# A four-layer network: the first two layers and the first attention steps put into one instruction stream

## The chip, the cores and the metric

The kernel runs on one core of one Trainium2 chip. The metric is device time in microseconds (us) of one launch, from start to end. Engines are named as in the profile: PE (TensorE, the matrix multiplier; PEld is its weight load), DVE (VectorE), ACT (ScalarE), POOL (GpSimd), and SP (SyncE, which here only issues DMAs and waits). They run side by side, each through its own list of instructions in order, and meet only by semaphores.

## What is computed

The input x holds 8 batches of 128 tokens with 512 features. Four layers follow each other, each added to its input:

```python
x = x + L0(x)   # x W0' + 2 * sum over two chosen experts of gate_e * (x A_e') B_e'
x = x + L1(x)   # x W1' + 0.5 * (x A1[label of the batch]) B1'
x = x + L2(x)   # attention: 32 query heads, 8 key heads, 512 cached keys from a page table + 128 new ones
x = x + L3(x)   # x W3' + bias + 2 * (x A3[adapter of the batch]) B3[adapter of the batch]
```

In layer 0 the two experts are those with the highest logits `x Wr'` (5 is added for the batch's own language), gated by a softmax over the two. In layer 2, q and k are normalised and turned by the rotary embedding, and cached keys past the batch's length are masked. All is float32. Each factor of a product is split into a high part (rounded for the fast matmul format) and a low part (the rest), and `matmul3` issues three matmuls, high·high, high·low and low·high.

## The kernel before

**Three blocks.** `build` calls `layer0`, `lora_layer` (layer 1) and `attention` (layers 2 and 3) one after another. Each opens a block of its own with one instruction list for each engine; where a block ends all five engines meet at a barrier.

**Layer 0** loads its weights (544 columns for the router and the experts' A, 2048 for W0) and those of layer 1 (2048 for W1) in five pieces, issued by SP. ACT copies each piece to its high part (`high_part`, L270), DVE makes the low part of the first two (`low_part_of`, L406), POOL of the other three (L157). PE starts with `route` when the first piece of 1296 columns is split. A batch is: `route` (12 matmuls of 136 columns), a chain on DVE of one-column and eight-column operations that chooses the experts and makes their gates (`choose` and `gate`, L417 to L445, with one exponential on ACT between), `times_w` (12 matmuls of 512), a transpose of the gated products (`transpose_h`, L519), `times_b` (3 matmuls), and the addition to x (`add`, L456). Batches go through two sets of PSUM banks (`SP[u]`, `PP[u]`, `MT[u]`), and the middle ones are a loop (`over_batches`). Beside this DVE works out the angles of the rotary embedding (`find_angles` ahead of the first split, `reduce_angles` L383 to L390 behind it), ACT takes their sine and cosine (L286, L287), and POOL makes tables from them (L339, four operations over 1024 columns), then the row numbers of the cached keys (L350) and the split of layer 1's adapters (L151, L153).

**Layer 1** copies x of a batch, transposes it on PE (L760), splits it (L679, L719), multiplies by the adapter, W1 and the second adapter matrix, adds (L731), transposes the sum (L767), splits that (L693, L735), and SP stores it to DRAM as `x_parts` (L642), from which attention loads it once per step (L924). Beside it the eight pieces (640 columns) of the first head group's attention weights are loaded, copied (L704) and split (POOL, L157), and POOL gathers the cached keys of the first two steps (L567).

**Attention** is 64 steps (8 head groups by 8 batches). Step j's projections, key and query transposes (L1423, L1430, L1438) are made one step ahead of its scores; POOL normalises, splits one weight piece and gathers keys in every step. Each `score` (six matmuls of 320 columns) fills the one `score_bank`, so DVE's `mask_max` (L1243) must have read it before the next. `over_steps` writes the first steps out and loops over the rest. Layer 3 runs at the end.

## Time and profile before

| | before |
|---|---|
| median of 3 runs (lowest to highest) | 1306.7 us (1305.86 to 1308.8) |
| time of the profiled execution | 1310.35 us |
| its span, first to last instruction | 1307.8 us |
| PE busy over the span | 1246.4 us (95%) |
| PE busy in the first 160 us | 112.15 us, mean granted clock 0.90 |
| PE busy from 240 to 1240 us | 997.92 us, mean granted clock 1.00 |

The profiled execution spends 2.55 us outside its span. A granted clock of 1.00 is TensorE at 2.4 GHz and 0.50 is 1.2 GHz; a stretch between the two levels mixes both. A row of the timeline gives an instruction's start and its duration, and in brackets how long its engine was idle before it and what ended that.

### The profile page before, as it was taken

What the parts mean: (1) busy time and instruction counts of PE and PEld (TensorE: products, weight loads), DVE (VectorE), ACT (ScalarE), POOL (GpSimd) and SP (SyncE); (2) the same over time, 40 slices, a digit from 0 to 9 for tenths busy, and PEclk for the clock granted to TensorE, in tenths of its full rate; (3) what the DMA queues carried; (4) which work ended last, traced back from release to release, by engine and by line L of the source; (5) the groups of instructions that cost most, each with busy time, mean ns of one, the idle gap of its engine ahead of it and who ended that gap; (6) DMA issues with size and microseconds to landing.
All of it is one profiled execution on the core that took longest, in us unless ns stands there. A gap on an engine that the chain in (4) does not pass through costs nothing.

```text
span 1307.8 us, 28168 instructions
## 1 busy us (share of the span) xinstructions
PE 1246.4 (95%) x7360; PEld 1083.7 (83%) x7360; DVE 996.0 (76%) x2267; ACT 762.2 (58%) x2016; POOL 836.8 (64%) x1081
## 2 busy tenths in 40 slices
PE   2889599999999999999999999999999999999999
PEld 2678488888888888888888888888888888888877
DVE  5844377888888888888888888888888888878753
ACT  2225366666666666666666666666666666666641
POOL 3532376677777776677777776677777776676631
PEclk9889789999999999999999999999999999999999
DMA  6114332223232323222222222223332333222101
GB/s 208 47 53 157 124 94 88 73 85 92 92 86 85 92 92 85 78 85 88 92 86 88 89 92 85 77 86 88 92 92 81 89 92 91 71 87 69 54 9 57
DMA packets 51531, 113.60 MB, mean 87 GB/s; under 512 B 9770, under 2 KB 20402, under 8 KB 51506
## 3 DMA queue, kind: packets, MB, share of 16 engines
q1 hardware_dynamic: 36450, 75.10, 17.2%
q0 software_dynamic: 12288, 33.57, 10.2%
q10 hardware_dynamic: 2768, 4.62, 1.0%
q8 instruction: 13, 0.21, 0.1%
q14 instruction: 12, 0.10, 0.0%
HBM read 106.95 MB, written 6.30 MB: 87 GB/s over the span
## 4 chain that ended last, share of the span: by engine, by line
PE 86%; POOL 3%; DVE 2%; issue 2%; DMA 2%; ACT 1%; POOLq 0%; SPq 0%; ACTq 0%; DVEq 0%
PE SP L72 11%; PE SP L73 11%; PE SP L74 11%; PE PP L1463 10%; PE MB L72 6%; PE MB L74 6%; PE MB L73 6%; PE MA L74 5%; PE MA L72 5%; PE MA L73 5%; PE SP L1430 2%; PE SP L1423 2%; POOL KV L567 1%; DMA KV<-in_kv_cache,rows 1%; PE MB L1438 1%
## 5 line engine op out<-in xcount | busy, mean ns | idle before, releaser
L567 POOL DMA_INDIRECT KV<-in_kv_cache,rows x256 | 253.3, 989 | 112.5 <-issue 62.0
L1097 ACT ACTIVATE PH<-PP 128x512 fp32r<-128x512 f32 x320 | 190.5, 597 | 204.9 <-PE MA L74 104.9
L1007 POOL TENSOR_SCALAR S<-S,rinv 128x640 f32<-128x640 f32 x256 | 206.1, 805 | 130.9 <-DVE rinv L1258 129.9
L1243 DVE CUSTOM_DVE_ANT_0 S<-SP,mask 128x640 f32<-128x640 f32 x256 | 209.8, 820 | 49.2 <-PE SP L74 34.8
L1088 ACT ACTIVATE S<-S,nbias,rstd 128x640 f32<-128x640 f32 x256 | 234.8, 917 | 7.7 <-DVE nbias L1252 7.7
L1262 DVE TENSOR_TENSOR PL<-PP,PH 128x512 fp32r<-128x512 f32 x320 | 218.4, 683 | 21.5 <-ACT PH L1097 14.7
L1463 PEld LDWEIGHTS PP<-ident,S 128*128 128x128 f32 x1280 | 155.2, 140 | 34.9 <-DVE PL L1262 0.9
L1463 PE MATMUL PP<-ident,S 128*128 128x128 f32 x1280 | 181.3, 272 | 0.6 <-DVE PL L1262 0.6
L72 PE MATMUL SP<-KTP,QTP 128*128 128x320 f32 x512 | 168.8, 330 | 2.2 <-DVE mx L1243 1.6
L73 PE MATMUL SP<-KTP,QTP 128*128 128x320 f32 x512 | 158.4, 309 | 0.0
L74 PE MATMUL SP<-KTP,QTP 128*128 128x320 f32 x512 | 158.1, 309 | 0.0
L72 PE MATMUL SP<-WH,X 128*128 (+1 forms) x336 | 143.7, 428 | 8.1 <-DMA X<-x_parts 8.0
L1252 DVE SCALAR_TENSOR_TENSOR nbias<-mx,rstd 128x1 f32<-128x1 f32 x256 | 144.9, 566 | 2.5
L72 PE MATMUL MA<-PH,VH 128*128 128x512 f32 x320 | 141.8, 443 | 0.5 <-DVE PL L1262 0.4
L73 PE MATMUL SP<-WL,X 128*128 (+1 forms) x336 | 135.9, 404 | 0.0
L74 PE MATMUL SP<-WH,X 128*128 (+1 forms) x336 | 135.6, 404 | 0.0
L74 PE MATMUL MA<-PH,VL 128*128 128x512 f32 x320 | 126.4, 395 | 0.0
L73 PE MATMUL MA<-PL,VH 128*128 128x512 f32 x320 | 125.2, 391 | 0.0
L157 POOL TENSOR_TENSOR WL<-Wraw,WH 128x640 f32 (+1 forms) x66 | 102.8, 1558 | 27.0 <-ACT WH L704 17.1
L72 PE MATMUL MB<-WH,OH 128*128 (+1 forms) x256 | 106.1, 415 | 0.0
L72 PEld LDWEIGHTS SP<-KTP,QTP 128*128 128x128 f32 x512 | 96.8, 189 | 9.0 <-DVE mx L1243 2.8
L73 PEld LDWEIGHTS SP<-KTP,QTP 128*128 128x128 f32 x512 | 97.1, 190 | 5.3
(213 smaller groups left out, 2897.8 us busy)
## 6 DMA issues: line engine op xcount, KB each, us to landing
X<-x_parts SPq DMA_DIRECT2D x64, 512.0 KB, 4.0
Wraw<-in_W SPq DMA_DIRECT2D x66, 320.0 KB, 3.2
mask<-mask_rows SPq DMA_DIRECT2D x64, 128.0 KB, 3.3
KV<-in_kv_cache,rows POOLq DMA_INDIRECT x256
x_parts<-KTP SPq DMA_DIRECT2D x8, 512.0 KB, 3.3
S<-in_xT ACTq DMA_DIRECT2D x8, 256.0 KB, 2.9
resid<-in_x ACTq DMA_DIRECT2D x1, 2048.0 KB, 9.8
out<-resid SPq DMA_DIRECT2D x8, 256.0 KB, 2.0
```

Of the source, the lines that this page charges most:

```text
L72: pe.matmul(out, lhs[0], rhs[0], start=start, stop=False)
L73: pe.matmul(out, lhs[0], rhs[1], start=False, stop=False)
L74: return pe.matmul(out, lhs[1], rhs[0], start=False, stop=stop)
L157: return nc.gpsimd.tensor_tensor(lo, src, f32(hi), ALU.subtract)
L567: pool.indirect_dma_start(v["KV"][:, half, t, :], None, v["kv_cache"], bass.IndirectOffsetOnAxis(ap=v["rows"][:, half, t:t + 1], axis=0))\
L1007: pool.tensor_scalar(S[:, j.half, h, :], S[:, j.half, h, :], rinv[:, j.half, h:h + 1], 1.0, ALU.mult, ALU.mult).then_inc(probs, 1)
L1088: act.activation(s, s, ACT.Exp, bias=nbias[:, j.half, h:h + 1], scale=rstd[:, j.half, h:h + 1], accum_out=rsum[:, j.half, h:h + 1]).then_i ...
L1097: act.activation(P_parts(t)[0], pT_banks[t % 2], ACT.Copy).then_inc(p_high, 1)
L1243: dve.tensor_tensor_reduce(out=halves(S[:, j.half, h, :]), in0=halves(score_bank)[:, :, 0:NK // 2], in1=halves(mask[:, j.half, :]), scale=1.0,
L1252: dve.scalar_tensor_tensor(out=nbias[:, j.half, h:h + 1], in0=mx[:, j.half, h:h + 1], scalar=-1.0, in1=rstd[:, j.half, h:h + 1], op0=ALU.m ...
L1262: dve.tensor_tensor(P_parts(t)[1], pT_banks[t % 2], f32(P_parts(t)[0]), ALU.subtract).then_inc(p_split, 1)
L1463: last = pe.transpose(pT_banks[t % 2][:, h * T:(h + 1) * T], S[:, j.half, h, t * P:(t + 1) * P], ident[:, :])
```

## The change

The three functions become one, `program`, with one block. `over_batches` and its loop are gone: each engine runs eight written-out slots. Slot k holds layer 0 for batch k, the routing of batch k+1, half of W0 for batch k+1, layer 1 for batch k-1 and the transposes of layer 1's result for batch k-2. Projections of attention's step 0 stand in slot 6, its transposes in slot 7; its scores are mixed with what is left of layer 1's last batch and with the projections of step 1. `over_steps` starts at step 1. The layers share banks, one each: `route_bank`, `base_bank`, `h_bank`, `xT_bank`, `y_bank`. Weights of layers 0 and 1 are loaded and split in nine parts (544 columns and eight times 512); DVE splits the first five, POOL the last four. xT of the later batches and all stores go through SP's queue, among the weight pieces. The copies of x ahead of layer 1 and of its result behind it on ACT (L674, L689) are gone, since layer 1 reads and writes the rows of `resid`. The angles are found at the end of slots 0 and 1; sine and cosine are taken in slot 2; then POOL makes the tables.

```diff
-        layer0(nc, sem, locals())
-        lora_layer(nc, sem, locals(), "l1", W_BASE1 + WG)
-        attention(nc, sem, locals())
...
+        program(nc, sem, locals())
...
-def over_batches(eng, body):
-
-
-    half = B // 2
-    body(0, 0, 0)
-    body(1, 1, half)
-    with eng.Fori(1, half - 1) as m:
-        body(2 * m, 0, m)
-        body(2 * m + 1, 1, m + half)
-    body(B - 2, 0, half - 1)
-    body(B - 1, 1, B - 1)
...
+    route_bank, base_bank = SP[0][:, 0:AR], SP[0][:, DM:2 * DM]
+    h_bank, xT_bank, y_bank = PP[0][:, 0:T], PP[1][:, :], MA[:, :]
...
+                sp.wait_ge(yT_split, k + 1)
+                for part in range(2):
+                    last = sp.dma_start(x_parts[k, :, part, :], f32(yT_parts(k)[part]))
+                    last.then_inc(x_stored if k < B - 1 else last_x_stored, 16)
...
+            def beginning():
+                for i in range(KC + 1):
+                    load_part(i)
+                load_xT(1)
+                sp.dma_start(Braw, v["bcat0"].rearrange("k (a n) -> k a n", a=REP)).then_inc(b0_in, 16)
+                for i in range(KC + 1, 2 * KC + 1):
...
+                    load_part(i)
+                sp.wait_ge(ids_in, 16)
+                for b in range(B):
+                    a = sp.value_load(ids_i[0:1, b:b + 1], min_val=0, max_val=v["a1"].shape[0] - 1)
+                    sp.dma_start(adapters[:, b * KC * R1:(b + 1) * KC * R1],
+                                 v["a1"][bass.ds(a, 1), :, :].rearrange("a p n -> p (a n)")).then_inc(adapters_in, 16)
...
+                    if k + 2 < B:
+                        load_xT(k + 2)
+                    load_first_piece(k)
+                    if k >= 2:
+                        store_x(k - 2)
+                    if k == 3:
+                        sp.wait_ge(mask_made, 1)
+                        sp.dma_start(mask_rows, mask[0:B, 0, 0:L]).then_inc(mask_stored, 16)
...
+                load_x(Step(0, 2))
+                store_x(B - 2)
+                sp.wait_ge(w_split, 1)
+                load_piece(AHEAD)
+                load_x(Step(0, 3))
+                store_x(B - 1)
+                load_mask(Step(0, 2))
+
+            beginning()
...
+                for i in range(KC):
+                    pool.wait_ge(part_high, KC + 2 + i)
+                    v["low_part"](part_hi_lo[KC + 1 + i][1], part_hi_lo[KC + 1 + i][0], part_raw[KC + 1 + i])\
+                        .then_inc(rest_split, 1)
+                split_adapters()
+                split_first_piece(0)
...
+                find_key_rows()
+                split_first_piece(1)
+                make_tables()
+                split_first_piece(2)
...
+                for i in range(3, 6):
+                    split_first_piece(i)
+                k_rope_sums(Step(0, 0))
+                q_rope_sums(Step(0, 0))
+                split_first_piece(6)
+                norms(Step(0, 0))
+                split_first_piece(7)
+                pool.wait_ge(hT_done, B)
+                gather(pool, v, 1, 1, rows_copied, kv_loaded)
+                split_piece(NPIECE, 1)
+                step(Step(0, 0))
...
+            def slot(k):
+                high_h(k)
+                if k > 0:
+                    high_x1(k - 1)
+                if k + 1 < B:
+                    gate_weights(k + 1)
+                if k > 0:
+                    high_low(k - 1)
+                if k > 1:
+                    high_yT(k - 2)
+                if k + 2 < B:
+                    high_x(k + 2)
+                if k == 2:
+                    act.wait_ge(angles, 1)
+                    act.activation(sinv, red, ACT.Sin).then_inc(sines, 1)
+                    act.activation(cosv, redc, ACT.Sin).then_inc(sines, 1)
+                if k == 6:
+                    q_squares(Step(0, 0))
+                    kv(Step(0, 0))
+                if k == 7:
+                    act.wait_ge(base_done, B)
+                    kT(Step(0, 0))
+                high_first_piece(k)
+                if k == 7:
+                    qT(Step(0, 0))
+                    knT(Step(0, 0))
+
...
+                act.activation(B0_parts[0].rearrange("p (a n) -> p a n", a=REP), Braw, ACT.Copy).then_inc(b_high, 1)
+                gate_weights(0)
+                for i in range(KC + 1, 2 * KC + 1):
+                    high_part(i)
...
+                high_low(B - 1)
+                exp(first, 1)
+                high_yT(B - 2)
+                kv(second)
+                w_high_part(AHEAD, 2)
+                q_squares(second)
+                exp(first, 2)
+                exp(first, 3)
+                act.wait_ge(x_stored, 32 * (B - 1))
+                kT(second)
+                qT(second)
+                knT(second)
+                high_yT(B - 1)
+                act.wait_ge(last_x_stored, 32)
+                v_high_part(first)
...
+            def slot_step(k):
+                low_h(k)
+                if k > 0:
+                    low_x1(k - 1)
+                if k + 1 < B:
+                    choose(k + 1)
+                if k > 0:
+                    low_low(k - 1)
+                if k > 1:
+                    low_yT(k - 2)
+                if k + 1 < B:
+                    gate(k + 1)
+                if k == 6:
+                    dve.wait_ge(tabs_done, 4)
+                    q_rope_mults(Step(0, 0))
+                    k_rope_mults(Step(0, 0))
+                add(k)
+                if k + 2 < B:
+                    low_x(k + 2)
+                if k == 7:
+                    kT(Step(0, 0))
+                if k > 0:
+                    add1(k - 1)
+                if k == 0:
+                    find_angles()
+                if k == 1:
+                    reduce_angles()
+                    wrap_angles()
+                if k == 3:
+                    make_masks()
+                if k == 7:
+                    qT(Step(0, 0))
+                    k_norm(Step(0, 0))
+                    knT(Step(0, 0))
+
...
+                low_x(1)
+                dve.wait_ge(b_high, 1)
+                dve.tensor_tensor(B0_parts[1].rearrange("p (a n) -> p a n", a=REP), Braw,
+                                  f32(B0_parts[0]).rearrange("p (a n) -> p a n", a=REP), ALU.subtract).then_inc(b_split, 1)
+                gate(0)
+                find_selections()
+                for k in range(B):
...
+            def slot(k):
+                transpose_h(k)
+                if k > 0:
+                    transpose_x1(k - 1)
+                if k + 1 < B:
+                    route(k + 1)
+                times_w0(k, range(KC // 2, KC))
+                if k > 0:
+                    times_a1(k - 1)
+                if k > 1:
+                    transpose_y(k - 2)
+                if k == 6:
+                    for c in range(KC):
+                        q_project(Step(0, 0), c)
+                    kv_project(Step(0, 0))
+                if k == 7:
+                    k_transpose(Step(0, 0))
+                if k > 0:
+                    times_w1(k - 1, range(KC // 2))
+                times_b0(k)
+                if k == 7:
+                    q_transpose(Step(0, 0))
+                if k > 0:
+                    times_w1(k - 1, range(KC // 2, KC))
+                if k + 1 < B:
+                    times_w0(k + 1, range(KC // 2))
+                if k > 0:
+                    times_b1(k - 1)
+                if k == 7:
+                    kn_transpose(Step(0, 0))
+
+            def beginning():
+                route(0)
+                times_w0(0, range(KC // 2))
+                for k in range(B):
+                    slot(k)
+                first, second, third = (Step(0, n) for n in range(3))
+                q_project(second, 0)
+                q_project(second, 1)
+                pe.wait_ge(added, B)
+                score(first, 0)
+                transpose_x1(B - 1)
+                q_project(second, 2)
+                times_a1(B - 1)
+                score(first, 1)
+                transpose_y(B - 2)
+                kv_project(second)
+                q_project(second, 3)
+                score(first, 2)
+                times_w1(B - 1, range(KC // 2))
+                score(first, 3)
+                k_transpose(second)
+                times_w1(B - 1, range(KC // 2, KC))
+                times_b1(B - 1)
+                q_transpose(second)
+                kn_transpose(second)
+                transpose_y(B - 1)
+                q_project(third, 0)
+                q_project(third, 1)
+                pe.wait_ge(y_done, B)
+                pe.wait_ge(yT_split, B)
```

PE, before, where layer 0 ends and layer 1 begins (PH holds layer 0's B, QTP layer 1's A, MA and MB are banks; L519 is `transpose_h`, L760 the transposes of x):

```order
L519 MATMUL MB<-ident,KV 128x128 [waits l0_hT_split,l0_gated]
L72 MATMUL SP1<-PH,OH 128x512 [waits l0_hT_split]
L73 MATMUL SP1<-PL,OH 128x512
L74 MATMUL SP1<-PH,OL 128x512
L232 UNCONDITIONAL_BRANCH
L754 UNCONDITIONAL_BRANCH [waits barrier_Pool_Activation_PE_DVE_SP_release]
L760 MATMUL MA<-ident,S 128x128 [waits l1_x_copied]
```

PE, after, from slot 1 to slot 2 (MA is now the bank of layer 1's result, PH and PL its adapter; L1545 is `transpose_h` of layer 0's batch 2, L1557 the transposes for layer 1's batch 1):

```order
L74 MATMUL SP0<-WH,QTP 128x512
L72 MATMUL MA<-PH,OH 128x512 [waits l1_low_split]
L73 MATMUL MA<-PL,OH 128x512
L74 MATMUL MA<-PH,OL 128x512
L1545 MATMUL PP0<-ident,KV 128x128 [waits l1_low_split,l0_gated]
L1557 MATMUL PP1<-ident,resid 128x128 [waits l1_yT_split,l0_added]
```

The branches and the barrier are gone, and work of both layers alternates.

DVE, before, from the split of x for batch 0 to the first logits (S, roped and rt hold angles and tables):

```order
L411 TENSOR_TENSOR X<-S,X 128x512
L406 TENSOR_TENSOR WL<-tabs,WH 128x1296 x2
L383 SCALAR_TENSOR_TENSOR S<-S 128x512
L384 SCALAR_TENSOR_TENSOR S<-S 128x512
L385 SCALAR_TENSOR_TENSOR S<-S 128x512
L386 TENSOR_SCALAR roped<-S 128x512
L387 TENSOR_SCALAR S<-roped 128x512
L388 TENSOR_TENSOR roped<-roped,S 128x512
L389 TENSOR_SCALAR S<-S 128x512
L390 TENSOR_SCALAR roped<-roped 128x512
L411 TENSOR_TENSOR X<-S,X 128x512
```

DVE, after, from the end of slot 1 to the start of slot 2:

```order
L1187 TENSOR_TENSOR resid<-MA,resid 128x512
L1088 SCALAR_TENSOR_TENSOR S<-S 128x512
L1089 SCALAR_TENSOR_TENSOR S<-S 128x512
L1090 SCALAR_TENSOR_TENSOR S<-S 128x512
L1094 TENSOR_SCALAR roped<-S 128x512
L1095 TENSOR_SCALAR S<-roped 128x512
L1096 TENSOR_TENSOR roped<-roped,S 128x512
L1097 TENSOR_SCALAR S<-S 128x512
L1098 TENSOR_SCALAR roped<-roped 128x512
L1168 TENSOR_TENSOR OL<-PP,OH 128x128
L1178 TENSOR_TENSOR QTP<-PP,QTP 128x512
```

The eight operations on the angles left the way to the first logits and stand between two slots, ahead of the splits for slot 2 (L1168, L1178).

ACT, before, at attention's step 0 (L1056, L1057 and L1048 read step 1's projections, L1083 copies a weight piece, L1088 is the exponential of step 0's scores):

```order
L1083 ACTIVATE WH<-Wraw 128x640 [waits a_w_loaded]
L1088 ACTIVATE S,rsum<-S,nbias,rstd 128x640 [waits a_nbias]
L1056 ACTIVATE KV<-MB 128x128 [waits a_k_mults]
L1057 ACTIVATE squares,ssq<-MB 128x128
L1088 ACTIVATE S,rsum<-S,nbias,rstd 128x640 [waits a_nbias]
```

ACT, after, at the same place (L787 splits layer 1's result of batch 6, L647 copies the weight piece, L652 is the exponential, L628 the copy of the transposed keys of step 1):

```order
L652 ACTIVATE S,rsum<-S,nbias,rstd 128x640 [waits a_nbias]
L787 ACTIVATE KTP<-PP1 128x512 [waits l1_stored,l1_yT]
L620 ACTIVATE KV<-MB 128x128 [waits a_k_mults]
L621 ACTIVATE squares,ssq<-MB 128x128
L647 ACTIVATE WH<-Wraw 128x640 [waits a_w_loaded]
L612 ACTIVATE squares,ssq<-SP1 128x128 [waits a_q_mults]
L612 ACTIVATE squares,ssq<-SP1 128x128 x3
L652 ACTIVATE S,rsum<-S,nbias,rstd 128x640 [waits a_nbias] x2
L628 ACTIVATE KTP<-SP1 128x512 [waits a_kT,l1_stored]
```

The weight piece moved behind the store of batch 6, whose split stands three rows above it, and ahead of two exponentials.

## Rows read from the trace of the kernel before

**Rows 1.** Waits of PE from 22 to 170 us.

```profile
PE PP L72 <- DVE WL L406: 22.8, 1, 22.8
PE SP L72 <- DMA X<-x_parts: 8.0, 1, 8.0
PE MB L519 <- DVE KV L445: 5.8, 1, 5.8
PE SP L1430 <- DVE KTP L1224: 5.7, 2, 3.4
PE MA L760 <- ACT S L674: 1.7, 1, 1.7
```

**Rows 2.** Timeline of PE; start us, duration us, engine line op.

```profile
22.78 0.48 PE L72 MATMUL PP<-WH,X 128*128 128x136 f32 x1 [22.78 <-DVE WL L406]
...
30.45 0.23 PE L72 MATMUL PP<-WH,X 128*128 128x136 f32 x1
...
54.92 0.23 PE L72 MATMUL PP<-WH,X 128*128 128x136 f32 x1
...
59.83 0.22 PE L72 MATMUL PP<-WH,X 128*128 128x136 f32 x1
...
113.75 0.45 PE L72 MATMUL SP<-WH,X 128*128 128x512 f32 x1
...
119.44 0.45 PE L72 MATMUL SP<-WH,X 128*128 128x512 f32 x1
...
168.75 0.47 PE L72 MATMUL SP<-KTP,QTP 128*128 128x320 f32 x1
```

**Rows 3.** Windows; stretch, length, busy us by engine, granted clock, DMA.

```profile
44.00:47.30 3.30, 3.16 (x7) 2.36 (x8) 2.87 (x13) 0.48 (x2) 2.71 (x9) 0.50 0.20 71
84.00:88.50 4.50, 4.50 (x14) 3.58 (x14) 0.93 (x3) 0.86 (x2) 3.51 (x4) 0.53 0.66 218
138.70:142.70 4.00, 3.97 (x9) 3.14 (x10) 0.00 (x0) 0.74 (x1) 0.73 (x1) 0.50 0.58 209
150.00:152.70 2.70, 2.70 (x8) 2.12 (x9) 0.89 (x2) 1.11 (x3) 0.00 (x0) 0.50 0.00 0
166.00:168.75 2.75, 2.75 (x7) 2.18 (x8) 1.68 (x4) 0.90 (x2) 1.76 (x2) 0.50 0.08 28
```

**Rows 4.** Timeline of POOL: last of four table operations, adapter split, weight split.

```profile
41.06 2.35 POOL L339 TENSOR_TENSOR tabs<-rt,KV 128x1024 f32<-128x1024 f32 x1
...
49.34 1.29 POOL L153 TENSOR_TENSOR VL<-S,VH 128x512 fp32r<-128x512 f32 x1
...
120.77 1.57 POOL L157 TENSOR_TENSOR WL<-rt,WH 128x640 f32 x1 [3.84 <-ACT WH L704]
```

**Rows 5.** Timeline of DVE: the gate's operations, addition, angles, masked maximum.

```profile
24.07 0.68 DVE L383 SCALAR_TENSOR_TENSOR S<-S 128x512 f32<-128x512 f32 x1
...
28.22 0.42 DVE L390 TENSOR_SCALAR roped<-roped 128x512 f32<-128x512 f32 x1
...
41.05 2.38 DVE L440 TENSOR_SCALAR KV<-rt,KV 128x8 f32<-128x8 f32 x1
...
54.36 0.28 DVE L438 TENSOR_SCALAR KV<-rt,KV 128x8 f32<-128x8 f32 x1
...
55.28 0.68 DVE L456 TENSOR_TENSOR resid<-SP,resid 128x512 f32 x1
...
170.59 0.82 DVE L1243 CUSTOM_DVE_ANT_0 S<-SP,mask 128x640 f32<-128x640 f32 x1 [2.17 <-PE SP L74]
```

**Rows 6.** Timeline of ACT, the first split of x; timeline of SP's queue, the adapters.

```profile
7.39 0.63 ACT L261 ACTIVATE X<-S 128x512 fp32r<-128x512 f32 x1 [3.98 <-DMA S<-in_xT]
...
22.76 11.50 SPq L253 DMA_DIRECT2D S<-in_a  x8
```

**Rows 7.** Page, DMA issues: count, KB each, median us to landing.

```profile
Wraw<-in_W SPq DMA_DIRECT2D x66, 320.0 KB, 3.2
...
x_parts<-KTP SPq DMA_DIRECT2D x8, 512.0 KB, 3.3
```

970 lines of the change are left out of this document (424 added, 546 removed).

## The prediction

> **What bounds the kernel now.** I read the table of windows first: from 240 us on PE is busy all the time at full clock, and nothing of the change reaches there, so every step behind the first ones keeps its time. Then PE's waits [rows 1] and its timeline [rows 2], with one marker, the start of step 1's scores at 168.75 us. Everything before the marker is rebuilt, everything behind it is the old code. The reader is to see four things. PE has nothing to do for 22.78 us. Then come ten more rows of waits, 28.1 us in all: 8.0 for attention's first x after the store and load at the second border, 5.8 for layer 0's gate, 5.7 for the transposed keys, 1.7 at the first border, and six small ones of 6.9. Third, the granted clock: in five stretches it is 0.50 or 0.53, that is 1.2 GHz, while PE works [rows 3]. Each begins behind a wait. The start does too: 12 matmuls of 136 and 12 of 512 columns take 7.67 us (22.78 to 30.45), about twice their full-speed time. Fourth, the work at full speed: a batch of layer 0 takes 59.83 - 54.92 = 4.91 us, one of layer 1 119.44 - 113.75 = 5.69 [rows 2], so the two take 8 x 10.60 = 84.8.
>
> Steps 0 and 1 up to the marker last 168.7 - 138.7 = 30.0. Waits take 8.2 of it (5.7, and 2.5 of small ones), and half of about 10.6 us at the low clock (4.0, 2.7, 2.75 [rows 3] and some 1.2 on either side) is another 5.3: 16.5 of work. Work is then 101.3. Before: 168.75 = 22.8 start + 28.1 waits + 101.3 work + 16.6, which is what the low clock and small gaps cost. The work stays. What changes is the other three terms.
>
> **The start.** ACT splits the first x at 7.39 [rows 6], but DVE finds angles first and then splits 2592 columns. After, the first x leads ACT's queue and the first piece is 544 columns instead of 1296. I put x's arrival at 5.8 (less is queued ahead), then 0.6 for each of two copies on ACT and 0.7 for the low part on DVE: PE starts at **8.0**, with 1.5 to either side.
>
> **Waits of the first gate.** DVE's L440, 0.28 alone (L438, of the same form, stands for it), took 2.38 us beside a table operation of POOL, and both ended at 43.4 [rows 4, 5]. Operations that read two SBUF operands or a scalar column stand still until POOL's current one ends; those that read PSUM do not. A gate has four such operations in a chain. In the new order POOL's four splits of W1 begin when ACT is through with the first gate's exponential, just when the gate's chain starts. They take 1.29 each [rows 4], and each lets one DVE operation pass: the gate is ready at about 18.3, PE has run dry at 13.1: **5.2**.
>
> **Second gate.** SP's eight adapter loads take 11.5 us [rows 6] and sit behind eleven other issues, so they land near 20. POOL then splits for 6 us (three pairs, 1.29 and half of it), over batch 1's gate, and W0 for batch 1 needs `add(0)`, queued behind that gate: **2.9**.
>
> **Angles.** The eight operations take 28.64 - 24.07 = 4.6 us [rows 5], and now sit between slots 1 and 2, ahead of `low_h(2)` and `low_x1(1)`; PE has 3.2 us of other work before it needs those: 3.1, and 0.9 more if POOL's weight split meets them: **4.0**.
>
> **Tables.** Four of 2.35 us [rows 4], now in slot 2 or 3, hold up one gate. PE has most of a slot in hand, where before it stood for 5.8: **1.0** (0 to 2.2).
>
> **One bank for W0.** `times_w0(k+1)` waits for `add(k)`. By my walk through a slot DVE ends the gate 0.25 us too late for it, in about six slots: **1.5**. The POOL splits could make it more (rival two).
>
> **Slot 7.** `q_transpose` needs DVE's key split, which is behind `add(7)`: two operations of 0.68 and the hand-over, 1.6. `kn_transpose` is behind `add1(6)` and the query split: 1.9. Together **3.5**. Then step 1's projection needs weight piece 8. Its copy on ACT is behind `knT(0)`: 0.3 + 0.7 + POOL's 1.57 and hand-overs: **2.8**.
>
> **Step 0's scores.** PE's work here is 14.7 us. Waits: 0.9 for `low_x1(7)`; 1.6 for the third masked maximum, behind the rope products; and one long chain. SP issues piece 9 only after storing batch 6 (split at +8.7 us from the first score, issued by 10.1), the load takes 3.2 [rows 7], and ACT stands at its copy ahead of two exponentials and the copy of the keys. So `q_transpose(1)` comes at +18.5, where it was at +11.6 in the old step 0. That is 3.5 more, and 0.7 for the last two transposes: **6.7**.
>
> Waits: 5.2 + 2.9 + 4.0 + 1.0 + 1.5 + 3.5 + 2.8 + 6.7 = 27.6. So I expect the waits to move rather than to go.
>
> **Clock.** In the old trace 2.3 us of waiting was followed by low clock up to 168.75 [rows 3], while 0.9 was not. Half of the work behind each longer wait is lost: 2.6 at the start, 2.4 and 1.5 behind the gates, 2.0 behind the angles, 1.0 behind the tables, 3.5 for the waits of slot 7 and the end: **13.0**, against 16.6.
>
> **Behind the marker.** Layer 1's last result is split and stored from VL and VH, and ACT may copy the values into VH only when that store (3.3 [rows 7]) has landed, 3.3 us past the marker. DVE splits them before step 1's first `mask_max`, which comes at +3.9 instead of +1.8 [rows 5]: 2.1, with some clock **2.5**.
>
> **Sum.** 8.0 + 101.3 + 27.6 + 13.0 + 2.5 = 152.4, against 168.75: 16.3 saved. On the profiled execution that is 1310.35 - 16.3 = 1294.0. It stands 3.65 above the median of the runs, so for the median I take 1306.7 - 16.3 = **1290.4**. The barriers themselves cost little beyond the waits counted; the copies that ACT loses (0.6 each) were not on the path.
>
> **Rival one, more is saved.** POOL's splits come at other moments than the gates, the adapters land early, and the waits fall to the structural ones: 0 and 1 for the gates, 3.1 for the angles, 3.5 and 2.8 for slot 7, 4 for step 0, 1.5 for the bank: 16. With fewer waits the clock costs 7. That is 17.6 more: 1273. For it: each wait is from my own placing of POOL's work against DVE's, to within a microsecond. Against: POOL's splits are released by the same events as the gates. Chance 0.22.
>
> **Rival two, less is saved.** Six slots lose one POOL split of 1.57 [rows 4] on DVE between gate and `add`, before the single bank: 9.4, and 3 of clock: 1303. Old double banks hid this: steady layer 0 had no wait for `add`. Chance 0.13.
>
> **Rival three, slower.** The short waits in every slot keep the clock at 0.50 through whole slots. PE worked 4.50 us at 0.53 in one stretch [rows 3]. A slot of 10.6 us of full-speed work loses 10.6 more at the low level. The gain is gone at 1.5 slots, and with four slots it is 42.4 - 16.3 = 26 slower: 1333. For it: single banks mean small waits every slot. Against: batches 2 to 7 of either layer ran at full clock with waits under 1 us. The Trainium skill, TensorE: Matmul & The Clock Gate, "A second HAM failure mode: psum-queue depth-cycling", tells of a kernel in which short idles at each bank kept moving the clock between its two levels; by that rule this rival would be the result, and the trace agrees with it only behind waits of 2.3 us and more. Chance 0.05.
>
> **The change does not do what it says**: if SP's one queue made the chain load, copy, split, load longer than a slot, the slots would follow SP. One piece costs 3.2 + 0.7 + 1.57 + 0.5 = 6.0 us of 10.6, so this needs a late POOL. At 11.5 us a slot it would leave 1297 to 1307. It is in rival two's side, with 0.02 for no change at all.
>
> **Chances.** Forecast 0.58, rivals 0.22, 0.13, 0.05, no change 0.02. Two tenths of a per cent, 2.6 us, is about what a measurement of this kernel can tell from no change; rival two lies partly inside that. Faster 0.88, within 0.06, slower 0.06. The range takes in rival one's time less 3 and stops short of rival two's centre: 1270 to 1301.
>
> **What would show it.** The first matmul near 8; the first gate's transpose near 18, its DVE operations ending with POOL's splits; `low_x1(1)` behind the angles; a wait of some 3 us for weight piece 8; ACT standing on the load of piece 9; step 1's scores at about 150. If the marker is at 135 or less, rival one holds; if the clock reads 0.50 in slots 3 to 6, rival three. I would be wrong most simply if the gates do not wait for POOL.

## The result, and the profile after

| | before | after |
|---|---|---|
| median of 5 runs (lowest to highest) | 1306.7 us (1304.37 to 1308.8) | 1299.85 us (1298.59 to 1301.55) |
| ratio of after to before, 95% interval | | 0.995 (0.9934 to 0.9967) |
| time of the profiled execution, its span | 1310.35, 1307.8 | 1299.85, 1298.0 |
| DVE busy over the span | 996.0 us | 1026.2 us |

The change saves 6.85 us by the medians, where I had forecast 16.3. The saving is real, its sign was right, and it lies inside the range, but it is less than half of the forecast. The profile of before stood 3.65 above its median and the one of after stands at its own, so the two profiled executions differ by 10.5.

I go through the trace from the front. PE's waits from 0 to 175 us (us in total, times, longest), to set beside [rows 1]:

```profile
PE SP L72 <- DVE WL L1121: 6.9, 1, 6.9
PE SP L72 <- DVE resid L1174: 6.4, 5, 1.9
PE SP L1313 <- DVE KTP L895: 5.4, 3, 3.7
PE SP L72 <- DVE mx L914: 5.1, 2, 4.2
PE PP L1545 <- DVE KV L1161: 4.9, 1, 4.9
PE PP L72 <- DVE QTP L1178: 4.8, 3, 2.8
PE SP L72 <- issue: 2.6, 1, 2.6
```

The 22.8 and the 8.0 of [rows 1] are gone. What is left is a start of 6.9 and many waits under 5. The same on PE's timeline (start us, duration, in brackets the idle time before and what ended it), to set beside [rows 2]; 147.56 is the marker:

```profile
6.86 0.45 PE L72 MATMUL SP<-WH,KTP 128*128 128x136 f32 x1 [6.86 <-DVE WL L1121]
...
17.22 0.48 PE L1545 MATMUL PP<-ident,KV 128*128 128x128 f32 x1 [4.90 <-DVE KV L1161]
...
45.44 0.33 PE L72 MATMUL PP<-QTP,PH 128*128 128x128 f32 x1 [2.80 <-DVE QTP L1178]
...
122.25 0.48 PE L72 MATMUL SP<-WH,X 128*128 128x512 f32 x1 [2.65 <-issue]
...
143.78 1.08 PE L1313 MATMUL SP<-ident,roped 128*128 128x128 f32 x4 [3.69 <-DVE KTP L895]
...
147.56 0.32 PE L72 MATMUL SP<-KTP,QTP 128*128 128x320 f32 x1
...
154.35 0.64 PE L72 MATMUL SP<-KTP,QTP 128*128 128x320 f32 x1 [4.17 <-DVE mx L914]
```

The marker comes 21.2 us earlier than before, the forecast said 18.8. Behind it stands the last row, a wait that the kernel before does not have. Its cause is on the timeline of all engines at that place:

```profile
147.71 0.43 SPq L384 DMA_DIRECT2D x_parts<-VL  x1
...
151.96 0.74 ACT L643 ACTIVATE VH<-KV 128x640 fp32r<-128x640 f32 x1 [5.39 <-DMA x_parts<-VL]
...
152.73 0.83 DVE L945 TENSOR_TENSOR VL<-KV,VH 128x640 fp32r<-128x640 f32 x1 [5.43 <-ACT VH L643]
153.47 0.82 DVE L914 CUSTOM_DVE_ANT_0 S<-SP,mask 128x640 f32<-128x640 f32 x1
```

The store of batch 7's result reads VH and VL and lands 4.2 us after its issue. ACT's copy of the values, DVE's split and the masked maximum follow. The maximum comes 5.9 after the marker, where it was 1.84 before ([rows 2], [rows 5]). PE then works at the low clock (length, busy by engine, granted clock):

```profile
154.40:160.40 6.00, 6.00 (x24) 5.61 (x25) 2.97 (x9) 2.59 (x8) 4.54 (x6) 0.51 0.28 84
```

At the next fixed point, the transpose of the new keys at the end of step 1 (167.89, before 183.13), 15.2 of the 21.2 are left.

**The loop.** Measured from one such transpose to the next, steps 3 to 60 last 17.380 us on average, before 17.319. The code is the same, but for 57 steps that is 3.5 us, and the distance from the first score of step 2 to that of step 63 grew by 3.4 (1058.49 against 1055.06). One group of DVE's instructions differs between the traces. It is the one-column `negative_max`; the groups are of DVE from 200 to 1200 us (count, busy us, mean ns, idle before), first before, then after:

```profile
L1252 DVE SCALAR_TENSOR_TENSOR nbias<-mx,rstd 128x1 f32<-128x1 f32 x231 | 137.9, 597 | 2.0
```

```profile
L923 DVE SCALAR_TENSOR_TENSOR nbias<-mx,rstd 128x1 f32<-128x1 f32 x229 | 179.4, 784 | 2.0
```

Only the operation of head 2 stands so long. On the timeline of one step, before:

```profile
505.53 0.73 POOL L983 TENSOR_TENSOR roped<-rt 128x256 f32<-128x256 f32 x1
505.81 0.47 DVE L1252 SCALAR_TENSOR_TENSOR nbias<-mx,rstd 128x1 f32<-128x1 f32 x1
...
506.25 0.80 POOL L1007 TENSOR_SCALAR S<-S,rinv 128x640 f32<-128x640 f32 x1
...
507.02 1.56 POOL L157 TENSOR_TENSOR WL<-Wraw,WH 128x640 f32 x1
```

and after:

```profile
490.53 0.73 POOL L466 TENSOR_TENSOR roped<-rt 128x256 f32<-128x256 f32 x1
490.79 2.81 DVE L923 SCALAR_TENSOR_TENSOR nbias<-mx,rstd 128x1 f32<-128x1 f32 x1
491.25 0.80 POOL L490 TENSOR_SCALAR S<-S,rinv 128x640 f32<-128x640 f32 x1
...
492.02 1.55 POOL L153 TENSOR_TENSOR WL<-Wraw,WH 128x640 f32 x1
```

In the first, DVE gets through at the boundary between POOL's last rope sum and its normalise (506.25). In the second it misses that boundary and stands until POOL's weight split ends. POOL's next instruction starts 0.1 us behind that split (493.67). I call this a stand (over 2 us). Before has 35 in 57 steps, after 52.

**The ending** lost 2.0 us more. Both traces have the same two waits of PE there, of 0.59 and 1.89 us. Behind the second this execution of after fell to the low clock and that of before did not (the last three numbers are granted clock, DMA share and GB/s; before, then after):

```profile
1247.00:1252.00 5.00, 4.89 (x33) 4.57 (x34) 2.91 (x8) 2.49 (x5) 0.80 (x1) 1.00 0.00 0
```

```profile
1235.00:1240.00 5.00, 4.69 (x20) 4.22 (x21) 2.32 (x7) 2.19 (x6) 0.81 (x1) 0.66 0.00 0
```

### The profile page after: what moved, and what is told of

The parts are those of the page before. It is cut to its first block, busy times and chain, and to the rows that moved or that the text cites. A ratio compares the mean times of both kernels' runs of the same rounds, so it can differ in the third digit from the quotient of the medians.

```text
span 1298.0 us, 27947 instructions
## 1 busy us (share of the span) xinstructions
PE 1250.1 (96%) x7360; PEld 1081.0 (83%) x7360; DVE 1026.2 (79%) x2261; ACT 754.8 (58%) x2004; POOL 832.8 (64%) x1082
## 4 chain that ended last, share of the span: by engine, by line
PE 88%; DVE 5%; issue 2%; POOL 2%; DMA 1%; ACT 1%; SPq 0%; POOLq 0%; DVEq 0%; ACTq 0%
PE SP L72 11%; PE SP L74 11%; PE SP L73 11%; PE PP L1346 10%; PE MB L74 7%; PE MB L73 7%; PE MB L72 7%; PE MA L72 6%; PE MA L74 6%; PE MA L73 6%; PE SP L1313 3%; PE SP L1306 2%; PE MB L1321 1%; POOL KV L164 1%; DVE KV L1158 0%
## 5 line engine op out<-in xcount | busy, mean ns | idle before, releaser
L652 ACT ACTIVATE S<-S,nbias,rstd 128x640 f32<-128x640 f32 x256 | 234.9, 918 | 6.4 <-DVE nbias L923 6.4
L923 DVE SCALAR_TENSOR_TENSOR nbias<-mx,rstd 128x1 f32<-128x1 f32 x256 | 185.5, 725 | 2.5
L153 POOL TENSOR_TENSOR WL<-Wraw,WH 128x640 f32 (+1 forms) x69 | 107.3, 1555 | 18.4 <-ACT WH L791 15.7
L72 PE MATMUL SP<-WH,X 128*128 (+1 forms) x272 | 114.0, 419 | 2.6 <-issue 2.6
L74 PE MATMUL SP<-WH,X 128*128 (+1 forms) x272 | 108.5, 399 | 0.0
L73 PE MATMUL SP<-WL,X 128*128 (+1 forms) x272 | 107.5, 395 | 0.0
```

The lines of the kernel that those rows point to most:

```text
L72: pe.matmul(out, lhs[0], rhs[0], start=start, stop=False)
L73: pe.matmul(out, lhs[0], rhs[1], start=False, stop=False)
L74: return pe.matmul(out, lhs[1], rhs[0], start=False, stop=stop)
L153: return nc.gpsimd.tensor_tensor(lo, src, f32(hi), ALU.subtract)
L652: act.activation(s, s, ACT.Exp, bias=nbias[:, j.half, h:h + 1], scale=rstd[:, j.half, h:h + 1], accum_out=rsum[:, j.half, h:h + 1]).then_i ...
L923: dve.scalar_tensor_tensor(out=nbias[:, j.half, h:h + 1], in0=mx[:, j.half, h:h + 1], scalar=-1.0, in1=rstd[:, j.half, h:h + 1], op0=ALU.m ...
```

## The experiments

All were timed beside the kernel before, in four groups; its median in them was 1308.1, 1312.8, 1309.8 and 1307.8, so I compare ratios, and medians only inside a group. The last columns come from one traced execution of each kernel: the marker, the transpose that ends step 1, the mean of steps 3 to 60, the stands in 57 steps, and the busy time of `negative_max` from 200 to 1200 us. A trace need not stand for the median: that of b_pad was the fastest of its 12 executions, 5.3 us below their median, and those of a_nbias, b_dose2 and a_yT were 3 to 4 above theirs.

| kernel | median | ratio to before | marker | end of step 1 | mean step | stands | us |
|---|---|---|---|---|---|---|---|
| before | 1306.7 | 1 | 168.75 | 183.13 | 17.319 | 35 | 137.9 |
| after | 1299.85 | 0.995 | 147.56 | 167.89 | 17.380 | 52 | 179.4 |
| a_yT | 1297.31 | 0.992 (0.9904 to 0.9935) | 152.55 | 167.29 | 17.378 | 46 | 166.1 |
| a_piece9 | 1298.98 | 0.9935 (0.9916 to 0.9953) | 148.02 | 165.03 | 17.384 | 49 | 173.0 |
| a_pad5 | 1298.61 | 0.9935 (0.9919 to 0.9952) | 149.97 | 169.26 | 17.314 | 45 | 161.3 |
| a_nbias | 1289.69 | 0.9855 (0.9834 to 0.9876) | 152.26 | 171.52 | 17.190 | 0 | 90.1 |
| b_pad | 1311.08 | 0.9993 (0.9982 to 1.0005) | 168.81 | 183.20 | 17.248 | 19 | 99.9 |
| b_nbias | 1304.84 | 0.9947 (0.9931 to 0.9962) | 168.02 | 182.33 | 17.215 | 0 | 84.8 |
| a_gate | 1301.15 | 0.9918 (0.9901 to 0.9935) | 150.94 | 170.23 | 17.375 | 54 | 182.3 |
| a_best | 1284.73 | 0.9793 (0.9775 to 0.981) | 147.37 | 163.60 | 17.190 | 0 | 88.0 |
| a_again | 1303.30 | 0.9949 (0.9934 to 0.9964) | 151.54 | 168.91 | 17.395 | 52 | 179.4 |
| a_nbias2 | 1288.98 | 0.984 (0.9825 to 0.9855) | 151.25 | 167.47 | 17.184 | 0 | 89.8 |
| b_nbias2 | 1304.85 | 0.9962 (0.995 to 0.9975) | 167.62 | 181.90 | 17.196 | 0 | 85.2 |
| b_dose | 1306.21 | 0.9975 (0.9967 to 0.9984) | 166.38 | 180.60 | 17.259 | 0 | 38.7 |
| b_dose2 | 1306.92 | 0.9993 (0.9982 to 1.0004) | 167.29 | 181.59 | 17.333 | 40 | 149.5 |
| a_early | 1301.31 | 0.9946 (0.9933 to 0.996) | 149.68 | 168.11 | 17.399 | 53 | 181.9 |

### The last result out of the way of the values (a_yT)

```diff
-    last_yT = B0_parts
+    last_yT = PH[:, 2, :], PL[:, 2, :]
...
                 act.wait_ge(pT_done, KT * j.n + t + 1)
+                if j.fixed and j.n == 0 and t == 2:
+                    act.wait_ge(last_x_stored, 32)
...
-                act.wait_ge(last_x_stored, 32)
                 v_high_part(first)
```

> The changed kernel with layer 1's last transposed result kept in the third pair of PH and PL instead of VH and VL, so that ACT's copy of the values in step 0 no longer waits for the last store; ACT waits for that store only ahead of its third copy of step 1. Theory (the last store holds VH, and that alone makes step 1 lose 5.95 us where I had 2.5): the first masked maximum of step 1 comes about 2 us after step 1's first score instead of 5.9, PE's wait of 4.17 us behind that score goes and with it the low clock up to 160, so 3 to 5 us of the marker's 21.2 come back and the median is near 1295.5. Rival (the copy into VH stands on the page gather or on PE's order as well): less than 1 us comes back, median 1299 to 1300.

PE's timeline and DVE's at the marker of this kernel:

```profile
152.55 0.32 PE L72 MATMUL SP<-KTP,QTP 128*128 128x320 f32 x1
...
153.75 0.82 DVE L915 CUSTOM_DVE_ANT_0 S<-SP,mask 128x640 f32<-128x640 f32 x1 [0.77 <-PE SP L74]
```

The maximum now follows 1.2 after the marker, the wait of 4.17 is gone, and from the marker to the end of step 1 it takes 14.74 us (after 20.33, before 14.38): of the 5.95 lost, 5.6 come back. The theory holds. The ratio fell by 0.003, 3.9 us, with intervals that just meet.

### Weight piece 9 ahead of a store (a_piece9)

```diff
-                store_x(B - 2)
                 sp.wait_ge(w_split, 1)
                 load_piece(AHEAD)
+                store_x(B - 2)
```

> The changed kernel with SP issuing weight piece 9 (and step 3's x) ahead of nothing but POOL's split of piece 8: the two stores of batch 6's result come after it instead of before. Theory (piece 9 sits behind those stores and ACT stands on it, so that step 1's key transposes are 3.7 us late): ACT's copy of piece 9 waits 2 us less, PE's wait at step 1's key transposes falls from 3.69 to 1.5 to 2.5, marker near 146; batch 6's store lands about 1 us later and holds the copies of ACT for step 1's keys. Median 1297.5 to 1299. Rival (the load's own time and POOL's split set it): marker within 0.5 of 147.56, median 1299.5 to 1300.5.

```profile
144.03 0.63 PE L1313 MATMUL SP<-ident,roped 128*128 128x128 f32 x4 [1.84 <-DVE KTP L895]
```

That row of PE's timeline had a wait of 3.69 in after (3.7 to 3.8 in five other traces with the old place), and it has 1.84. The place of the load was half of this wait, as the prediction's chain had it. In the ratio (0.0015, 2 us, with overlapping intervals) it does not show clearly.

### Where POOL's loop stands, and the order on DVE (a_pad5, a_nbias)

```diff
+                for _ in range(5):
+                    pool.wait_ge(const, 1)
                 step(Step(0, 0))
```

> The changed kernel with five more satisfied waits in POOL's stream just ahead of step 0, and nothing else: all of POOL's loop stands five instructions further in its memory. In the traces so far a step behind the first ones lasts 17.30 us before and 17.386 after, with the same code; in the changed kernel POOL's first gather of every odd step starts 0.09 us later behind the row copy. Theory (where the loop stands in POOL's memory makes that 0.09 and with it the longer step): with another place the gap of the odd steps is again near 1.02 us and the mean step falls below 17.35, so the median is 2 to 4 us lower than 1299.85. Rival (the longer step is one of two rhythms of DVE and POOL into which the loop falls by its start): the gap may stay or go, and the mean step is not tied to it; median within 1.5 us of 1299.85 or of 1296.

These waits fold into two instructions. In after POOL's first gather of an odd step comes 1.112 us behind the row copy, in an even one 1.019; before has 1.022 and 1.014. Here both were at 1.02, and the step fell to 17.314. That looked like the answer, but see b_pad and a_gate.

```diff
                     mask_max(now, 2)
+                    negative_max(now, 2)
                     inverse(now, 0)
...
-                if now.exists:
-                    negative_max(now, 2)
```

> The changed kernel with DVE's negative_max of head 2 moved in every step from behind the split of the third transposed probabilities to ahead of inverse(0), so that POOL's weight split has not begun when it runs. In the changed kernel's trace this operation takes 2.66 us on average for 0.15 of work, in 52 of 57 steps until POOL's split ends. Theory (this stand is what makes a step last 17.386 instead of 17.26 to 17.30): the operation takes under 0.4 us, the mean step falls to 17.2 to 17.3, median 1292 to 1296. Rival (PE is full and the stand costs nothing; the longer steps come from elsewhere): DVE's stand goes, the mean step stays within 0.03 of 17.386, median 1299 to 1301. Second rival (inverse(0) is now behind it and starts POOL's chain of normalise and split later): the step grows.

No stand is left, the step is 17.190, and the ratio falls by 0.0095, 12.4 us. That is more than the 3.5 us lost in the loop, since the kernel before has stands too. It is not the new order by itself that saves: steps of the old order that happened to have no stand were no longer (17.154 on average, see the section behind the experiments).

### The same two edits to the kernel before, and the first gate (b_pad, b_nbias, a_gate, a_best)

> The kernel before with thirty satisfied waits, which fold into fifteen instructions, in POOL's stream ahead of its first attention step: POOL's loop then stands at the changed kernel's place but for a multiple of 32 instructions. With two instructions more the changed kernel's first gather of odd steps came 1.022 us behind the row copy instead of 1.112, and its mean step was 17.314 instead of 17.380. Theory (the place of POOL's loop sets this, with nothing else of the change): here the gap of the odd steps goes from 1.022 to about 1.11, the mean step from 17.319 to about 17.38, and the median is 3 to 4 us above the kernel before. Rival (the place matters in another way, or not at all, and the shorter step of that run had another cause): gap at 1.02, step within 0.02 of 17.319, median within 1 us of the kernel before.

Missed: the gap of odd steps stayed at 1.021, and the ratio is that of no change. So the place of POOL's loop in memory, as this edit set it, makes neither the gap nor the loss. The fall to 19 stands and a step of 17.248 was read in the fastest of the 12 executions and does not show in the median. How far the count of stands varies between executions of one kernel is not known.

> The kernel before with DVE's negative_max of head 2 moved ahead of inverse(0), as in the changed kernel's run that took 10 us off. Theory (the stand behind POOL's split costs every step in either kernel): the mean step falls from 17.319 to 17.10 to 17.19, the operation stays under 0.5 us of stand, median 7 to 11 us below the kernel before. Rival (the kernel before had the short stand often enough and gains less than the changed one): 2 to 5 us.

The step fell to 17.215 and the ratio to 0.9947, 6.9 us at the rate of before's 1306.7. The stands cost the kernel before something too, though less.

```diff
+                pool.wait_ge(gated, 1)
                 for i in range(KC):
                     pool.wait_ge(part_high, KC + 2 + i)
```

> The changed kernel with POOL's four low parts of layer 1's weights held back until DVE has the first gate. Theory (these four splits hold the gate's DVE operations, each until the current one ends, as I put it for 5.2 us): the gate's last operation and PE's transpose of it come at 13.5 to 15 instead of 17.2, PE's wait there falls from 4.9 to 1 to 2.5; the splits end near 20 instead of 17, layer 1's first weights and the adapters come 3 us later, and part of the gain is lost in slot 1. Marker 0 to 3 us earlier. Rival (the gate is slow by its own chain of small operations, not by POOL): the transpose stays within 0.7 of 17.2 and the marker is later by up to 3. The place of POOL's loop is one instruction off here, so the mean step is a second reading of its effect.

All of PE's longer waits of this kernel from 12 to 28 us:

```profile
13.56 0.48 PE L1546 MATMUL PP<-ident,KV 128*128 128x128 f32 x1 [1.11 <-DVE KV L1162]
...
21.95 0.48 PE L72 MATMUL SP<-WH,QTP 128*128 128x512 f32 x1 [1.32 <-DVE resid L1175]
...
26.72 0.33 PE L72 MATMUL SP<-WH,KTP 128*128 128x136 f32 x1 [2.58 <-DVE KTP L1127]
```

The first gate's wait falls from 4.90 to 1.11, so it was POOL's four splits. But the wait of 0.99 on `add` is now 1.32, one of 2.58 is new, PE's matmul behind the addition of slot 1 comes 0.8 later than in after (37.83 against 37.03), and the marker is at 150.94, close to the mean of 150.7 for the changed kernel's code. Its first gathers of odd steps were at 1.024, as with a_pad5, and yet it has 54 stands and a step of 17.375: so the gap does not carry the loss either. Its ratio of 0.9918 is 4 us below that of after (0.995), with intervals that just meet. Neither the marker nor the step explains it, and it stays open.

> The changed kernel with four edits together: last transposed result in PH and PL, piece 9 ahead of batch 6's stores, the five waits on POOL, negative_max of head 2 ahead of inverse(0). If they add, from 1299.85: 2.5 for the result's place, 1 for the piece, 10 for the order on DVE; the waits' 1 to 4 only if the order on DVE has not already taken POOL's lateness off the path. Theory: the step no longer hangs on POOL's split, so the waits add nothing: mean step 17.19, median near 1286. Rival (POOL still sets it): mean step 17.12, median near 1282.5.

The four edits together give 0.9793: 28.1 us below the kernel before in its group, four times what the change alone saves. This is the fastest kernel of the study, and it beats both. The waits on POOL added nothing to the step (17.190, as without them).

### The pair without the stand (a_nbias2, b_nbias2, a_again)

> The changed kernel with negative_max of head 2 ahead of inverse(0), again, now on one chip with the same edit to the kernel before. With the stand behind POOL's split gone from both, what is left between the two is the change itself, without the rhythm of the loop. From the traces: about 18 us saved at the marker, 5 to 6 given back in step 1, none in the loop: 11 to 13 us between the two. Rival (the loop's 4.5 us belong to the changed code in another way): 7 to 9 us between the two.

> The kernel before with the same order on DVE, on the same chip: the other half of the pair. Mean step 17.19 to 17.22 with no stand, marker at 168 to 169, 11 to 13 us above the changed kernel with that order; 7 to 9 above it by the rival.

> The changed kernel itself once more, beside the others on one chip. Its first profiled execution reached the marker at 147.56; three kernels with the same instructions up to there came to 149.97, 152.26 and 152.55, all with 25.8 to 27.2 us of waits, so the time at the low clock is what differs. Theory (step 1's first score lies at 150 to 152 in most executions; 13.0 of low clock was a good draw): marker 149 to 153, step 2 at 169 to 172, 45 to 56 stands, mean step 17.37 to 17.39. Rival (147.56 is this kernel's own): marker within 0.6 of it.

These three were timed together with the kernel before, at 1309.83. With the stand in both kernels the change gives 0.9949, 6.5 us. With the order on DVE changed in both it gives 0.984 / 0.9962 = 0.9878, 15.9 us (13 to 19 from the two intervals), more than I had expected from the traces. The first two groups give 0.9855 / 0.9947 = 0.9907, 12 us, less tightly. Taken apart, the stand costs the changed kernel 1303.30 - 1288.98 = 14.3 us and the kernel before 1309.83 - 1304.85 = 5.0. By the ratios of the first two groups it was 12.4 and 6.9. Their groups, DVE from 200 to 1200 us, of a_nbias2 and b_nbias2:

```profile
L923 DVE SCALAR_TENSOR_TENSOR nbias<-mx,rstd 128x1 f32<-128x1 f32 x232 | 89.8, 387 | 4.0
```

```profile
L1252 DVE SCALAR_TENSOR_TENSOR nbias<-mx,rstd 128x1 f32<-128x1 f32 x232 | 85.2, 367 | 4.0
```

### Moving POOL by a little (b_dose, b_dose2, a_early)

```diff
                     k_rope_sums(ahead)
+                    wait_apart(pool, k_roped, ahead.n + 1, passed)
                     q_rope_sums(ahead)
```

> The kernel before with one more wait of POOL in every step, between the rope sums of the keys and those of the queries, on the sums just made: it moves the rest of POOL's step back by some 0.05 to 0.15 us and nothing else. In 378 steps of seven traces negative_max of head 2, from 0.45 to 0.46 us after its start on, passed at once where POOL's last rope sum had ended by +0.45 (43 of 45 steps), and stood through POOL's normalise and weight split too where that ended at +0.48 or later (all 206); a step with the stand lasted 17.356 us, one without 17.154. Theory (tens of nanoseconds of POOL decide each step's stand): with the delay nearly every step has it, 50 or more of 57, the mean step goes from 17.319 to 17.36 to 17.40, the median is 2 to 5 us above the kernel before. Rival (the stand goes along with the longer step but does not make it): the stands rise, the mean step stays within 0.02 of 17.319.

I missed, and the miss teaches. The wait cost 0.42 us, not 0.05 to 0.15. One step of it on the timeline of POOL and DVE:

```profile
501.52 0.74 POOL L982 TENSOR_TENSOR roped<-rt 128x256 f32<-128x256 f32 x1 [0.37 <-POOL roped L983]
502.08 0.20 DVE L1253 SCALAR_TENSOR_TENSOR nbias<-mx,rstd 128x1 f32<-128x1 f32 x1
502.22 0.74 POOL L983 TENSOR_TENSOR roped<-rt 128x256 f32<-128x256 f32 x1
```

`negative_max` now asks just before another boundary, the one between the two rope sums, and passes there in 0.20 us. There are no stands, and the kernel before is 3.3 us faster, though all of POOL's later work in the step comes 0.4 later.

For b_dose2 the same kind of wait stands behind the gathers in the kernel before. For a_early the counter increments behind POOL's waits on `k_ready` and `qT_done` are left out, beside the five waits of a_pad5.

```diff
             .then_inc(v["kv_loaded"][half], 16)
+    wait_apart(pool, v["rows_copied"], j + 1, v["passed"])
```

> The kernel before with one more wait of POOL in every step, satisfied at once, behind its four gathers: a dose of one or two instructions, 0.03 to 0.08 us, where the last one gave 0.42 and opened a gap on POOL in which DVE passed. Theory (a boundary between POOL's last rope sum and its normalise that comes more than 0.45 us behind negative_max's start is missed): the boundary of even steps goes from +0.442 to +0.48 or later, 50 or more of 57 steps have the stand instead of 35, the mean step goes from 17.319 to 17.36 to 17.40, the median is 2 to 5 us above the kernel before. Rival (the count of stands is not set by this distance): 20 to 40 stands, median within 1 us of the kernel before.

```diff
-                    wait_apart(pool, k_ready, j.n, passed)
+                    pool.wait_ge(k_ready, j.n)
...
-                    wait_apart(pool, qT_done, j.n, passed)
+                    pool.wait_ge(qT_done, j.n)
```

> The changed kernel with the five waits ahead of POOL's step 0 and, in every step, two counter increments fewer on POOL between its gathers and the rope sums: the dose the other way, 0.03 to 0.1 us earlier. Theory: the boundary of even steps goes from +0.455 to +0.36 to +0.43, so that negative_max of head 2 passes there: under 15 of 57 stands, mean step 17.20 to 17.26, median 1290 to 1294 where the changed kernel is at 1300 to 1303. Rival (earlier POOL only moves the stand to another boundary): 40 or more stands, mean step 17.31 or more, median within 3 us of the changed kernel's.

Neither moved POOL by what was meant: measured from the start of the step, its last rope sum of even steps began 0.006 us later on average in b_dose2 than in before, and within 0.001 us of a_again in a_early. Medians stayed those of the parent kernels. Both are inconclusive: the added wait and the counter increments left out changed POOL's path by 0.006 us or less there. In b_dose2 the distance from `negative_max`'s start to the normalise went from 0.441 to 0.450 us in even steps, and their stands from 8 to 13 in 26. That is the theory's direction, but too little to test it. In a_early the gather's gap of 1.115 was back, in spite of the five waits.

## Why the prediction was wrong, step by step

**The step that failed** is in its second sentence: "nothing of the change reaches there, so every step behind the first ones keeps its time". I read PE as busy all the time, and did not ask whether anything decided within a step by small distances. The loss there is 3.5 us in the first two traces and 4.3 in the means below. By the pair of medians the stands take 14.3 - 5.0 = 9.3 us more from the changed kernel, by the first two groups 12.4 - 6.9 = 5.5, and by the mean steps 5.3: the changed kernel loses 57 x (17.375 - 17.188) = 10.7 and the kernel before 57 x (17.300 - 17.206) = 5.4. So the stands make at least about half of the gap of 9.45 between forecast and result. That 9.3 is nearly the whole gap is no proof that they are all of it.

That the stand is the cause of the longer step is shown by taking it away in both kernels. Why the changed kernel has it more often is shown only in part. In 378 of the 399 steps of seven traces with the old order on DVE, I set how long after `negative_max`'s start POOL's last rope sum ended against the stand. Up to 0.45 us, 2 of 45 steps had one; at 0.46, 36 of 65; at 0.47, 55 of 61; at 0.48 and more, all 207. The 21 steps left out, three in each trace, have POOL's rope sums elsewhere, and none of them has a stand. Steps with a stand last 17.356 on average, without it 17.154, so 17 stands more are worth 3.4 us, the loss in the loop. In odd steps nearly all have it in either kernel (23 of 24 before, 24 of 24 after); the difference lies in the even ones.

POOL's normalise starts 0.442 us after `negative_max` in the even steps of before (8 stands in 25) and 0.431 in b_pad (1). It is 0.452 in after (23), 0.455 in a_again (23) and 0.467 in a_gate (25). So 10 to 20 nanoseconds go with the difference. What shifts them by that much stays open, since the two doses meant for it hardly moved POOL.

**Behind the marker** I put 2.5. The mechanism was right (VH is held by the last store), the size was not: 5.95 in the first trace. In six kernels with that store, that copy and the first gate as they are (after, a_again, a_nbias, a_nbias2, a_pad5, a_early), the way from marker to the end of step 1 is 16.2 to 20.3, mean 18.5, against 14.2 to 14.4: 4.2. I took 3.3 for the store [rows 7], landing at +3.3. In the first trace its second half was issued at +0.15, took 4.2 and landed at +4.4, with 0.74 and 0.83 of copies still to come, and behind a wait of over 4 us came 6 us at a clock of 0.51. The landing is what varies: that half took 2.4 us in a_again and a_nbias2, where the way to the end of step 1 was 17.4 and 16.2 (2 to 3 lost, close to the 2.5 forecast), 3.7 in a_early (18.4), and 4.2 to 4.4 in after, a_pad5 and a_nbias (19.3 to 20.3). Why one store takes 2.4 us and the next 4.4 is not shown.

**The start**, 8.0: 6.83 to 7.05 in all traces of the changed code. **The first gate**, 5.2: 4.90, with the splits and the gate's operations interlocked as foreseen:

```profile
11.63 5.18 POOL L153 TENSOR_TENSOR WL<-tabs,WH 128x512 fp32r<-128x512 f32 x4 [9.13 <-ACT WH L758]
...
13.09 1.31 DVE L1154 TENSOR_SCALAR KV<-rt,KV 128x8 f32<-128x8 f32 x1
14.32 1.30 DVE L1156 TENSOR_SCALAR KV<-rt,KV 128x8 f32<-128x8 f32 x1
15.66 1.18 DVE L1158 TENSOR_TENSOR KV<-KV 128x8 f32<-128x8 f32 x1
16.87 0.29 DVE L1161 SCALAR_TENSOR_TENSOR KV<-SP,KV 128x128 f32<-128x128 f32 x1
```

**The other waits.** Second gate 2.9: 1.0 and 1.25. Angles 4.0: 2.80, the structural part without POOL's. Tables 1.0 and single bank 1.5, together 2.5: 0.75, 1.90, 1.43 and 1.31, together 5.4. This term was mis-sized by more than two: in three slots POOL's weight split holds an operation of the gate ahead of `add`. One of them:

```profile
87.19 1.56 POOL L153 TENSOR_TENSOR WL<-Wraw,WH 128x640 fp32r<-128x640 f32 x1 [5.38 <-ACT WH L791]
...
87.35 1.42 DVE L1158 TENSOR_TENSOR KV<-KV 128x8 f32<-128x8 f32 x1
...
89.01 0.68 DVE L1174 TENSOR_TENSOR resid<-SP,resid 128x512 f32<-128x512 f32 x1
...
89.83 0.47 PE L72 MATMUL SP<-WH,KTP 128*128 128x512 f32 x1 [1.31 <-DVE resid L1174]
```

Slot 7, 3.5: 1.47 + 1.57. Piece 8, 2.8: 2.65. Step 0's scores, 6.7: 0.76 + 0.89 + 3.69. Together 26.4 against 27.6, because the errors cancel.

**The clock**, 13.0 against 16.6 before. The first trace gave 13.0 exactly, and that was luck. The same remainder (marker less start, waits and 101.3) over the seven kernels with after's code up to there is 13.0, 15.1, 15.3, 16.6, 17.0, 17.0 and 18.3, mean 16.0. The kernel before and its variants have 14.0 to 17.1, mean 15.7. So the clock saved nothing, and the marker's gain is 167.8 - 150.7 = 17.1 in the mean: 18.8 was forecast, and 21.2 was one trace. At the very start the low clock has to be told by the matmuls. Up to 20 us those of 136 columns follow each other every 0.21 us, where behind 30.45 in the kernel before it was 0.11, though the column of the granted clock reads 1.00 in both stretches.

**The ending** cost 1.2 in the mean: from the last such transpose to the end of the span it takes 70.7 us in ten traces of the changed code (69.4 to 72.2) and 69.5 in six of the old (68.9 to 70.5). I forecast nothing here.

**The sum in means of the traces**: 17.1 at the marker, 4.2 lost in step 1, 4.3 in the loop (57 steps by 17.375 less 17.300, the means of seven and of three traces), 1.2 at the end, 7.4 left. The medians say 6.5 to 6.85.

**From profile to median** I subtracted the whole saving, though before's profile stood 3.65 high. This did no harm to the sum, but 21.2 at the marker of one trace against 17.1 in the mean shows what one profile is worth.

**The rivals.** One (marker at 135 or less) is excluded by every trace. Two (a POOL split in six slots, 9.4 us) came in part, in three slots and with 4.6 us of waits, and its time of 1303 was nearer than mine, but most of what is missing lies in the loop, where it had nothing. Three did not come: in five windows of 10 us from 50 to 100 us the granted clock was 0.83 once and 1.00 four times, not 0.50. The Trainium skill, TensorE: Matmul & The Clock Gate, "A second HAM failure mode: psum-queue depth-cycling", tells of a kernel in which short idles at each bank keep moving the clock. This trace does not agree: waits at the single bank of 1.31 to 1.90 us in three slots came with one window of the five below 1.00.

## What to carry to other kernels

- Where DVE reads two SBUF operands in a small operation, look at what POOL does at that moment, and place it where POOL has not begun a chain of instructions. One line moved on DVE was worth 5 to 7 us to one kernel and 12 to 14 to the other, which is more than the whole rebuilt beginning seemed to give.
- A change far from a loop can come with another rhythm in the loop. Before a saving of half a per cent is forecast or believed, take that rhythm out of both kernels and compare those.
- When a buffer is borrowed for a last result, count the store from its issue to its landing, and all that follows on the engines that want the buffer.

## What the runs showed of the hardware that I had not expected

**DVE loses to a busy POOL for more than one instruction.** The Trainium skill, SBUF — State Buffer, "SBUF: two separate sides", says that whichever of the two starts first gets the shared port for the whole instruction. By that rule a stand would end with POOL's rope sum, after 0.47 us. The traces agree in the steps without a stand, in b_dose, and at the first gate, where each of POOL's splits let one DVE operation pass. They go beyond it elsewhere: the operation of after's step above let the boundaries at +0.47 and at +1.26 go by and came through only after 2.81 us, when POOL paused. Whether it got the first boundary changed over from nearly always to always not within 30 ns.

**The same wait does not always cost the same clock.** Windows from 45 us on, behind a wait of 2.80 us on PE in both kernels, which have the same code there: after, then a_nbias2.

```profile
45.00:50.00 5.00, 4.56 (x28) 4.07 (x29) 3.12 (x16) 3.04 (x6) 0.00 (x0) 1.00 0.06 22
50.00:60.00 10.00, 9.94 (x61) 8.40 (x60) 7.31 (x16) 5.55 (x10) 8.78 (x4) 1.00 0.23 69
```

```profile
45.00:50.00 5.00, 4.10 (x19) 3.90 (x20) 1.94 (x11) 1.22 (x4) 0.00 (x0) 0.63 0.00 0
50.00:60.00 10.00, 10.00 (x49) 8.30 (x47) 7.66 (x16) 5.68 (x8) 6.94 (x3) 0.85 0.24 79
```

**POOL's gather after a copy** took 1.11 or 1.02 us in the same code, and edits of waits ahead of it or in the loop changed which (1.02 in a_pad5 and a_gate, 1.11 again in a_early). What decides it is not shown, and no difference of time in these runs goes with it: the steps are 17.314 and 17.375 at the short gap and 17.399 at the long one.
